# x by features in the partitions: normalised by VectorE instead of turned by TensorE, in five of eight blocks

**Profiler page.** How to read it: one execution, slowest core, us unless ns; L and a number is a source line. 1 busy time by engine, 2 the same in 40 slices (tenths; PEclk the granted TensorE clock), 3 DMA queues, 4 the chain that set the end, 5 groups by cost and what they waited for, 6 DMA issues and landing times.

```text
span 2664.6 us, 37577 instructions; the slowest of 8 cores (2657.9 to 2664.6 us)
## 1 busy us (share of the span) xinstructions
PE 2599.1 (98%) x13320; PEld 1281.1 (48%) x13320; DVE 1256.2 (47%) x1903; ACT 596.1 (22%) x843; POOL 347.1 (13%) x756
## 2 busy tenths in 40 slices
PE   6999999999999999999999999999999999999997
PEld 5644444445444455444554445444464444644443
DVE  5304654227356444364444635346353463534625
ACT  5542210004321024200242003410134101341001
POOL 2101112112111001110011101011010110101102
PEclk9999999999999999999999999999999999999999
DMA  7987659943445543556336563355623556235440
GB/s 191 202 217 194 187 148 196 198 127 88 143 120 181 178 135 97 168 166 187 114 96 181 166 198 103 111 170 163 198 88 113 174 164 194 84 123 173 150 140 32
DMA packets 110457, 403.57 MB, mean 151 GB/s; under 512 B 12740, under 2 KB 12740, under 8 KB 108228
## 3 DMA queue, kind: packets, MB, share of 16 engines
q1 hardware_dynamic: 97460, 360.79, 43.4%
q0 software_dynamic: 12816, 40.38, 9.9%
HBM read 382.25 MB, written 58.72 MB: 165 GB/s over the span
## 4 chain that ended last, share of the span: by engine, by line
PE 90%; DMA 3%; DVE 3%; issue 1%; ACT 1%; POOL 0%; SPq 0%; DVEq 0%; ACTq 0%; POOLq 0%
PE ps L528 16%; PE ps L515 16%; PE ps L502 16%; PE ps L541 15%; PE ps L400 8%; PE ps L553 8%; PE ps L474 6%; PE ps L452 4%; DMA wr<-s_w 2%; DMA wf_sb<-x 1%; DVE xs L695 1%; ACT xs L1059 1%; DVE xs L698 1%; PE ps L429 0%; PE ps L360 0%
## 5 line engine op out<-in xcount | busy, mean ns | idle before, releaser
L502 PE MATMUL ps<-act,wr 128*128 128x512 bf16 x2048 | 452.7, 379 | 11.6 <-ACT act L1064 8.4
L541 PE MATMUL ps<-act,wr 128*128 128x512 bf16 x1792 | 402.3, 379 | 5.5 <-POOL act L1237 4.0
L528 PE MATMUL ps<-act,wr 128*128 128x512 bf16 x1536 | 348.9, 381 | 2.4 <-DMA wr<-s_w 2.4
L515 PE MATMUL ps<-act,wr 128*128 128x512 bf16 x1536 | 347.2, 379 | 0.0
L502 PEld LDWEIGHTS ps<-act,wr 128*128 128x128 bf16 x2048 | 199.1, 98 | 250.4 <-issue 17.3
L804 DVE TENSOR_TENSOR db<-ps,act 128x512 f32<-128x512 f32 x128 | 88.5, 692 | 460.6 <-PE ps L528 460.6
L541 PEld LDWEIGHTS ps<-act,wr 128*128 128x128 bf16 x1792 | 173.8, 98 | 214.9 <-issue 8.8
L528 PEld LDWEIGHTS ps<-act,wr 128*128 128x128 bf16 x1536 | 150.5, 98 | 185.3 <-issue 5.0
L515 PEld LDWEIGHTS ps<-act,wr 128*128 128x128 bf16 x1536 | 150.0, 98 | 181.0
L474 PE MATMUL ps<-xnT,wr 128*128 128x258 bf16 x2000 | 230.9, 274 | 5.3 <-DVE xs L698 4.2
L553 PE MATMUL ps<-xnT,wr 128*128 128x512 bf16 x1024 | 232.8, 380 | 0.0
(11 more groups left out here) (103 smaller groups left out, 2198.9 us busy)
## 6 DMA issues: line engine op xcount, KB each, us to landing
wr<-s_w SPq DMA_DIRECT2D x480, 512.0 KB, 3.8
s_w<-wr SPq DMA_DIRECT2D x80, 512.0 KB, 7.8
wr<-wst POOLq DMA_DIRECT2D x64, 512.0 KB, 9.1
h<-x SPq DMA_DIRECT2D x32, 512.0 KB, 5.9
o<-h SPq DMA_DIRECT2D x31, 512.0 KB, 6.1
h<-wst SPq DMA_DIRECT2D x11, 1024.0 KB, 6.4
x<-x SPq DMA_DIRECT2D x22, 512.0 KB, 5.7
ffs<-wst SPq DMA_DIRECT2D x5, 1024.0 KB, 6.3
```

The costliest lines, as they stand in the source:

```text
L502: i = e.matmul(bank(dt_bank(it, m)), wt(n, k), mt(ud[it], k), start=(k == 0), stop=(k == 15))
L515: i = e.matmul(bank(A_BANK[j % 3]), wt(n, k), mt(dl[it], k), start=(k == 0), stop=(k == 15))
L528: i = e.matmul(bank(B_BANK[j % 3]), wt(n, k), mt(dl[it], k), start=(k == 0), stop=(k == 15))
L541: i = e.matmul(bank(A_BANK[c_ring(it, m)]), wt(n, k), mt(xh[it], k), start=(k == 0), stop=(k == 15))
```

**Old kernel.**

| what | before |
|---|---|
| time, median of 3 (lowest to highest) | 2668.92 us (2668.03 to 2669.3) |
| profiled execution: its own time, its span | 2666.11 us, 2664.6 us |
| TensorE busy (PE) | 2599.1 us, 98% |
| VectorE busy (DVE) | 1256.2 us, 47% |
| ScalarE busy (ACT) | 596.1 us, 22% |
| GpSimd busy (POOL) | 347.1 us, 13% |
| read from and written to HBM | 382.25 MB, 58.72 MB |
| chain that ended last | PE 90%, DMA 3%, DVE 3%, issue 1%, ACT 1% |

**Task.**

```python
xz = layernorm(x) @ W_in.T;  u, z = split(xz)          # 1024 -> 2 x 2048
u = silu(depthwise_conv3(u) + conv_b)
A = -exp(A_proj);  delta = softplus(u @ W_dt.T)
dA = exp(delta @ A.T);  dBu = (delta @ B_proj.T) * u
xs = dA * xs + dBu;  ds = ds + u * xs                  # along the tokens
y = (xs @ C_proj) * z * ds
x = x + layernorm(y @ W_out.T)
x = x + layernorm(layernorm(x) @ W[idx] + b[idx])
```

**Change tried.** For blocks 3 to 7 the host also hands over x with features in the partitions (`xt`, shifted by one token as the tokens' own load is). The load by tokens and its statistics stay, and move forward into the delta stage and the scan stage of the phase before. Scale and shift of each token (two float32) go to a DRAM scratch of 4 KB and come back to all 128 partitions by a broadcast load of 512 KB; VectorE multiplies and adds them, eight chunks of 128 features by 512 tokens, in the C and z stage. ScalarE's normalisation, TensorE's transposes and ScalarE's copies of these blocks are gone; blocks 0 to 2 are as before.

```diff
-XPAIR = [1, 3, 5, 6]
+XAPP = [(), (0, 1), (2, 3), (), (4,), (5,), (6,), (7,)]
+XSTAT = (6, 8, 10, 12)
...
+        rb = xn.bitcast(F32)
...
 # TensorE
-                elif it < NIT - 1:
-                    if g == 0:
-                        e.wait_ge(a_xt, 5 * (it + 2))
-                    else:
-                        e.wait_ge(v_h, 2 * (4 * it + g))
                 else:
                     if g == 0:
                         e.wait_ge(v_f, 8 * it)
+                    elif it < NIT - 1:
+                        e.wait_ge(v_h, 2 * (4 * it + g))
...
                 if m == 0:
-                    e.wait_ge(a_xt, 5 * (it + 1))
+                    e.wait_ge(a_xt, halo_done(it))
+                    if it > 2:
+                        e.wait_ge(v_xa, xapp(it + 1))
...
-                    if 0 < ph < NPH - 1 and p in XPAIR:
-                        x_tile(it + 1, XPAIR.index(p))
...
 # VectorE
+            def x_chunk(it, k):
+                j = xapp(it) + k
+                a = slot(x1, k % 4, NW)
+                r = rb[:, :].rearrange("p (t j) -> p j t", j=2)
+                c = T - 1 if it == NIT - 1 else T
+                dst_ = xnT[it % 2][:, :].rearrange("p (k s w) -> p k s w", s=NSEQ, w=W)
+                if k == 0:
+                    e.wait_ge(r_in, 16 * (it - 2))
+                e.wait_ge(xt_in[k % 4], 16 * (j // 4 + 1))
+                e.tensor_tensor(a, a, r[:, 0, :], op=ALU.mult).then_inc(v_xm, 1)
+                e.wait_ge(v_xm, j + 1)
+                e.tensor_tensor(dst_[:, k, :, 2:2 + c], seqs(a)[:, :, 0:c],
+                                seqs(r[:, 1, :])[:, :, 0:c], op=ALU.add).then_inc(v_xa, 1)
...
+                    if 0 < ph < NPH - 1 and m in XSTAT:
+                        x_stats(it + 1, XSTAT.index(m))
                     for b in blocks(ph):
                         scan_unit(b, m)
...
-                    if it + 1 < NIT and p in XPAIR:
-                        x_stats(it + 1, XPAIR.index(p))
+                    if ph == 0 and p in (1, 3, 5, 6):
+                        x_stats(2, (1, 3, 5, 6).index(p))
+                    if 0 < ph < NPH - 1:
+                        for k in XAPP[p]:
+                            x_chunk(it + 1, k)
...
 # ScalarE
                 elif it + 1 < NIT:
-                    for t in range(4):
-                        x_norm(it + 1, t)
-                        x_turned(it + 1, t)
                     halo(it + 1)
...
 # GpSimd
                 for m in range(16):
                     round_xs(it, m)
+                    if it + 1 < NIT and m in XSTAT:
+                        norm(1, x_ord(it + 1, XSTAT.index(m)))
...
-                if it + 1 < NIT:
-                    for t in range(4):
-                        norm(1, x_ord(it + 1, t))
...
 # SyncE
+            def put_factors(it, t):
+                q = x_ord(it, t)
+                e.wait_ge(g_l[1], 3 * q + 3)
+                e.dma_start(s_r[it % 2, 256 * t:256 * (t + 1)].rearrange("(p j) -> p j", j=2),
+                            st(1, q, 15, 17)).then_inc(r_out, 16)
+
+            def get_factors(it):
+                e.wait_ge(r_out, 64 * (it - 2))
+                if it > 3:
+                    e.wait_ge(v_xa, xapp(it))
+                else:
+                    e.wait_ge(pe_x, x_ord(2, 3) + 1)
+                e.dma_start(rb[:, :], s_r[it % 2].partition_broadcast(128)).then_inc(r_in, 16)
+
+            def load_xt(it, k):
+                if k < 4:
+                    e.wait_ge(v_s[1], 3 * x_ord(it, 3) + 3)
+                else:
+                    e.wait_ge(v_xa, xapp(it) + k - 3)
+                e.dma_start(slot(x1, k % 4, NW), xtin[it, k]).then_inc(xt_in[k % 4], 16)
...
-                        if i == 44:
+                        if i == 28:
                             load_x(it + 1, 0)
                             load_x(it + 1, 1)
-                        if i == 69:
-                            load_x(it + 1, 2)
-                        if i == 75:
-                            load_x(it + 1, 3)
+                        if i in (47, 51):
+                            load_x(it + 1, 2 + (i - 47) // 4)
+                        if i == 60:
+                            for t in range(4):
+                                put_factors(it + 1, t)
+                        if i == 63:
+                            get_factors(it + 1)
+                        if i == 64:
+                            for k in range(4):
+                                load_xt(it + 1, k)
+                        if i in (70, 73, 75, 77):
+                            load_xt(it + 1, (70, 73, 75, 77).index(i) + 4)
```

More of the change, by code:

```diff
@@ L92, in xn_done, with xapp, halo_done @@
     return q + 1 if q < 2 else q
+def xapp(it):
+    return 8 * (it - 3)
+def halo_done(it):
+    return 5 * it + 5 if it < 3 else 13 + it
 def xt_done(it, t):
@@ L154, in build_program @@
     uu8 = nc.dram_tensor("uu8", [128, 8], F32, kind="ExternalInput").ap()
+    xtin = nc.dram_tensor("xt", [NIT, 8, 128, NW], F32, kind="ExternalInput").ap()
     oout = nc.dram_tensor("o", [NSEQ, L, DM], F32, kind="ExternalOutput").ap()
     s_w = nc.dram_tensor("s_w", [NT, 128, 2048], BF16, kind="Internal").ap()
+    s_r = nc.dram_tensor("s_r", [2, 2 * NW], F32, kind="Internal").ap()
     wffv = wff.rearrange("e d c -> (e d) c")
@@ L222, in build_program @@
         x_in = [sem("x_in0"), sem("x_in1")]
+        xt_in = [sem("xt_in%d" % i) for i in range(4)]
+        r_out = sem("r_out")
+        r_in = sem("r_in")
         h_in = [sem("h_in%d" % i) for i in range(4)]
@@ L252, in build_program @@
         v_y = sem("v_y")
+        v_xm = sem("v_xm")
+        v_xa = sem("v_xa")
         v_s = [None] + [sem("v_s%d" % i) for i in range(1, 5)]
@@ L356, in x_tile @@
                     e.wait_ge(a_xt, xt_done(it - 1, t + 2))
-                elif it >= 3 and t == 0:
-                    e.wait_ge(v_f, 8 * (it - 1))
                 for k in range(8):
@@ L391, in wo_tile @@
                         e.wait_ge(v_f, 8 * it)
-                    if g == 1:
+                    elif it < NIT - 1:
+                        e.wait_ge(v_h, 2 * (4 * it + g))
+                    elif g == 1:
                         e.wait_ge(v_y, 16 * NIT)
-                    if g == 3:
+                    elif g == 3:
                         e.wait_ge(v_h, 2 * (4 * it + 1))
@@ L1011, in x_turned @@
                 else:
-                    c = 127 if it == NIT - 1 and half == 1 else 128
                     lo = 2 + 128 * half
-                    e.activation(dstv[:, :, s, lo:lo + c], src[:, :, 0:c],
+                    e.activation(dstv[:, :, s, lo:lo + 128], src,
                                  AF.Identity).then_inc(a_xt, 1)
@@ L1020, in halo @@
                 b = xnT[it % 2][:, :].rearrange("p (c w) -> p c w", w=W)
-                e.wait_ge(a_xt, 5 * it + 4)
+                if it < 3:
+                    e.wait_ge(a_xt, 5 * it + 4)
+                elif it == 3:
+                    e.wait_ge(a_xt, 15)
+                else:
+                    e.wait_ge(v_xa, xapp(it))
                 e.activation(b[:, :, 0:2], a[:, :, T:T + 2],
@@ L1329, in load_x @@
                 r = min(128, L - lo)
-                e.wait_ge(a_x1, q - 2)
+                if it == 2:
+                    e.wait_ge(a_x1, q - 2)
+                elif t >= 2:
+                    e.wait_ge(v_s[1], 3 * (q - 2) + 3)
+                elif it == 3:
+                    e.wait_ge(a_x1, xn_done(2, t + 2))
+                else:
+                    e.wait_ge(v_xa, xapp(it))
                 e.dma_start(slot(x1, t % 2, DM)[0:r, :],
                             xin[s, lo:lo + r, :]).then_inc(x_in[t % 2], 16)
+            def put_factors(it, t):
[6 more added lines that the diff above has]
+                if it > 3:
+                    e.wait_ge(v_xa, xapp(it))
+                else:
+                    e.wait_ge(pe_x, x_ord(2, 3) + 1)
[3 more added lines that the diff above has]
+                    e.wait_ge(v_s[1], 3 * x_ord(it, 3) + 3)
+                else:
+                    e.wait_ge(v_xa, xapp(it) + k - 3)
+                e.dma_start(slot(x1, k % 4, NW), xtin[it, k]).then_inc(xt_in[k % 4], 16)
             def load_h(it, g):
@@ L1476 @@
         np.broadcast_to(np.asarray(L0_ffn_u, np.float32), (128, 8)))
+    xt_h = np.zeros((x.shape[0], NIT, 8, 128, T), np.float32)
+    xs_h = np.zeros((x.shape[0], L, DM), np.float32)
+    xs_h[:, :L - 1] = x[:, 1:]
+    xt_h[:] = xs_h.reshape(-1, NIT, T, 8, 128).transpose(0, 1, 3, 4, 2)
     nc = _get_nc()
@@ L1481 @@
         in_maps.append({
-            "x": x[c * NSEQ:(c + 1) * NSEQ], "wst": wst_h, "wo": wo_h, "wff": wff_h,
+            "x": x[c * NSEQ:(c + 1) * NSEQ],
+            "xt": np.ascontiguousarray(
+                xt_h[c * NSEQ:(c + 1) * NSEQ].transpose(1, 2, 3, 0, 4)).reshape(NIT, 8, 128, NW),
+            "wst": wst_h, "wo": wo_h, "wff": wff_h,
             "bff": bff_h, "cw": cw_h, "cb": cb_h, "lg8": lg_h, "uu8": uu_h,
```

**After the run.** Change in run time: -0.31%.

| what | before | after |
|---|---|---|
| time, median | 2668.7 us | 2660.8 us |
| ratio, 95% interval | | 0.9969 [0.9958, 0.998] |
| TensorE busy (PE), instructions | 2599.1 us, 13320 | 2591.3 us, 13160 |
| VectorE busy (DVE) | 1256.2 us | 1307.9 us |
| ScalarE busy (ACT) | 596.1 us | 550.4 us |

The ratio means 5 to 11 us less, 8.3 us at its middle. Some executions of these kernels ran disturbed, with the clock of one die or of both held low; they are left out of the times given.

A forecast was written before the change was run, and what follows sets the result against it. TensorE was taken to bound the C and z stage, busy 88.34 of 89.00 us. The sum was 2668.9 - 9.0 = 2659.9 us, nothing given back; predicted 2660.2 us, range 2657.5 to 2665.5, chance of faster 0.80.

The forecast's parts named there:

- twenty turned tiles: C and z stages of five blocks, four tiles each: leaving TensorE, they save 0.45 us each, 9.0 us in all.
- VectorE's new work: C and z stage: sixteen passes per block at 0.69 us, 11 us, covered because VectorE idles 56 of 89 us.
- The statistics: Scan stage: one tile's statistics take about 1.6 us and fit narrowly into VectorE's 2.14 us idle before a scan unit.
- The DRAM round trip: Scale and shift through DRAM: ends about when the second pair begins, some 10 us before the banks run out.
- ScalarE's share: ScalarE's normalisations and copies were off the path, so removing them gives nothing.
- The way to the other side: Five blocks: SyncE's queue held up, TensorE waits 3.8 us each, 19 us, ending at 2679 us; chance of slower 0.06.

**Why the prediction was right.**

The forecast was 2660.2 us, from a sum of 2659.9: twenty turned tiles leave TensorE at 0.45 us each, with nothing given back. What the 0.3 us between the two stand for it does not say. The kernel went from 2668.7 to 2660.8 us, ratio 0.9969 [0.9958, 0.998]. The steps of the sum held; that the forecast is as near as 0.6 us is in part luck, since the interval alone is 3 us wide to either side.

**The main cause is TensorE's time for the twenty turned tiles, and nothing else.** Five C and z stages held four of them each. Four of the five were 85.8 us long and became 84.04 us (1.79 us, 4 x 0.45); the fifth is blurred by late weight tiles, in both kernels, and with the stage ahead of it became 1.7 us shorter in the mean of the cores. With the transposes alone put back into the changed kernel, their result unread, the four clear stages were 85.82 to 85.85 us again and the one execution that can be compared took 2667.8 us. With seven of eight transposes taken out of the old kernel, where ScalarE then copied each tile unturned and all else was left as it was, those stages were 84.26 to 84.27 us and the ratio 0.997 [0.9956, 0.9983].

**The size came from distances between starts.** A turned tile of eight transposes shows a span of 0.61 us and each transpose one of 0.22 us, but the product behind the tile starts 0.45 us after it, 0.056 us per transpose, since TensorE overlaps them. Twenty spans would have made 12.2 us, and 160 single spans of 0.22 us 35 us; twenty distances make 9.0, and the four clear stages gave 1.8 each. The Trainium skill's page "TensorE: Matmul & The Clock Gate", section "Part 4: PE-mode transpose", gives about 275 ns for one 128x128 bf16 transpose in a kernel, most of it latency by that page; taken as a price it would make the change worth 44 us (an estimate, 160 times that figure), five times what the trace and the runs show.

**VectorE's new work was hidden, as forecast.** Sixteen passes of 0.69 us per block came to a stage in which it idled for more than half the time; a y unit that follows two chunks still waits 0.82 us for TensorE. With twice the passes (47.17 us busy in the stage for 36.46) the stage stayed at 84.04 us, ratio 0.9967 [0.9953, 0.9982]. The page "VectorE: DVE Perf Modes" of the Trainium skill, section "The TRN2 errata — SBUF-src ops pay a fixed extra latency per instruction", has 691 ns for a float32 add of two tensors of 512 elements; the trace's 0.68 to 0.69 us agrees.

**The statistics fitted into the scan stage, narrowly, as forecast.** The gap of 2.14 us ahead of a scan unit shrank to 0.65 us where a tile's statistics were put, the units kept their distance of 6.91 us, and the stage stayed at 110.51 us.

**The DRAM round trip was off the path; its margin was forecast at some 10 us, without rows for it.** In the C and z stage that was read line by line, the first chunk waited for its own 256 KB of x and not for scale and shift, by 0.73 us; in the other stages and on the other cores it waited by up to 4.5 us, always for x. With scale and shift fetched six weight tiles later the first chunk began 13.5 us later in the median, and TensorE then waited once in every such stage, 3.3 to 8.6 us, always by as much as the chunk's start lay behind 23.4 to 23.6 us into the stage. In the changed kernel the chunk starts 12.2 to 16.8 us into it, so the margin is 6.6 to 11.2 us by stage and core, 10.4 in the stage read line by line: the size was right, but it is no single number. That the margin is finite is shown too: this variant took 2695.53 us in its one execution, 35 us more.

**ScalarE's share gave nothing, as forecast.** It lost 46 us of busy time, and the stage's length followed the transposes in both directions: put back without ScalarE's work they gave the old length, and taken out, but for one in eight, with that work kept they gave 84.3 us.

The way to the other side that was named, a weight tile held up behind the new traffic in each of the five blocks, did not happen: on the slowest core, TensorE's waits for weights in these phases are two, of 3.0 and 1.0 us, against two of 2.4 and 1.6 us before. On every core, before and after, they are in the last of the five phases alone, 3.2 us per core before and 3.3 after.

**What to carry to other kernels.**

Price the removal of pipelined work on a saturated engine by the distance from its start to the next instruction's start, not by its span. Before moving work to an idle engine, find the ring that couples it to the busy one and count its slack in microseconds; here the three PSUM banks between TensorE's products and VectorE's y units left 7 to 11 us, so that 11 us of passes in a stage, two or four at a time, cost nothing, while a fetch that made them start 13.5 us later cost 35 us over the five stages. Read such a margin in more than one stage and on more than one core.

**What the runs showed of the hardware that was not expected.**

A long wait of TensorE cost more than its length. With scale and shift fetched six weight tiles later in the changed kernel, TensorE waited 4.51 us for VectorE in one C and z stage on core 5. The windows view of the stretches before, around the end of and behind that wait (the granted clock is the third number from the end) shows:

```profile
1551.00:1574.00 23.00, 22.34 (x104) 9.93 (x103) 7.41 (x11) 0.00 (x0) 1.26 (x2) 1.00 0.71 218
1580.00:1587.00 7.00, 4.70 (x12) 1.75 (x13) 6.48 (x11) 0.00 (x0) 0.00 (x0) 0.52 0.16 43
1587.00:1640.00 53.00, 53.00 (x247) 23.87 (x245) 21.00 (x32) 0.00 (x0) 0.00 (x0) 1.00 0.67 204
```

The granted clock is 1.00 before, 0.52 in the seven microseconds that hold the end of the wait and the products behind it, and 1.00 again: it fell to the lower of its two levels, 1.2 GHz, after the engine had stood idle. Eight z products take 3.57 us there, and 1.91 us just ahead of the wait. On that core this stage is 90.87 us long (1641.66 - 1550.79), 6.83 us more than 84.04, and 4.51 us of it are the wait; the other 2.3 us are, nearly all, the slow products. In the core's five stages the loss beyond the wait was 1.8 to 2.3 us each. The 0.66 us that TensorE waits behind GpSimd near the start of such a stage left the granted clock of the changed kernel's stage at 1.00.
